# Moving the last z groups and the decay exponents at the start of a chunked state-space scan on eight cores

**Profiler page.** How to read it: one execution, slowest core, us unless ns; L and a number is a source line. 1 busy time by engine, 2 the same in 40 slices (tenths; PEclk the granted TensorE clock), 3 DMA queues, 4 the chain that set the end, 5 groups by cost and what they waited for, 6 DMA issues and landing times.

```text
span 4288.7 us, 50832 instructions; the slowest of 8 cores (4259.7 to 4288.7 us)
## 1 busy us (share of the span) xinstructions
PE 3890.6 (91%) x17396; PEld 1696.4 (40%) x17396; DVE 1748.9 (41%) x2482; ACT 1512.2 (35%) x2192; POOL 405.0 (9%) x533
## 2 busy tenths in 40 slices
PE   7869999998999999999999779999999964657998
PEld 3334433343444444444444334444444421223443
DVE  4887424443111011011111663333333348678555
ACT  2323222313333342342333124444444441433334
POOL 0131111500000000000000000100101000000000
PEclk9979985999999999999999889999999975889999
DMA  7122420148999998998996118889999931445566
GB/s 176 64 64 52 76 50 1 43 106 214 253 244 224 230 239 215 230 240 219 227 228 180 46 39 166 163 172 161 171 160 174 161 60 38 118 121 185 191 206 217
DMA packets 195066, 656.42 MB, mean 153 GB/s; under 512 B 27176, under 2 KB 27496, under 8 KB 194624
## 3 DMA queue, kind: packets, MB, share of 16 engines
q1 hardware_dynamic: 144896, 488.70, 40.1%
q0 software_dynamic: 49920, 164.48, 24.5%
HBM read 740.66 MB, written 25.17 MB: 179 GB/s over the span
## 4 chain that ended last, share of the span: by engine, by line
PE 79%; DVE 9%; DVEq 4%; DMA 3%; issue 3%; ACT 2%; POOLq 0%; ACTq 0%; SPq 0%; POOL 0%
PE pb L637 21%; PE pb L492 19%; PE pb L504 10%; PE pb L741 7%; PE pb L538 7%; PE pb L583 3%; PE pb L926 2%; DVEq L1231 2%; DVE zrun L1200 2%; DMA wu<-wuT 2%; DVE td L1246 1%; PE pb L714 1%; PE pb L711 1%; PE pb L910 1%; PE pb L843 1%
## 5 line engine op out<-in xcount | busy, mean ns | idle before, releaser
L538 PE MATMUL pb<-z,td 128*128 128x512 bf16 x2048 | 494.6, 396 | 19.0 <-DVE tmp L1260 14.5
L492 PE MATMUL pb<-rms,wg 128*128 128x512 bf16 x2048 | 473.1, 385 | 20.8 <-DMA wu<-wuT 13.9
L637 PE MATMUL pb<-xq,tqg 128*128 128x512 bf16 x2048 | 466.0, 381 | 15.1 <-DVE xq L1146 15.1
L1581 ACT ACTIVATE p0w<-p0w 128x1024 f32<-128x1024 f32 x384 | 402.0, 1050 | 177.1 <-DMA p0w<-fgT 77.5
L492 PE MATMUL pb<-rms,wu 128*128 128x512 bf16 x2048 | 462.9, 379 | 0.0
L637 PE MATMUL pb<-xq,tqu 128*128 128x512 bf16 x2048 | 462.9, 379 | 0.0
L504 PE MATMUL pb<-g,wd 128*128 128x512 bf16 x2048 | 445.0, 379 | 0.0
L967 DVE TENSOR_TENSOR g<-stile,pb 128x512 bf16<-128x512 bf16 x128 | 88.0, 687 | 801.6 <-ACT stile L1521 801.6
L538 PEld LDWEIGHTS pb<-z,td 128*128 128x128 bf16 x2048 | 206.7, 101 | 277.3 <-issue 62.5
L492 PEld LDWEIGHTS pb<-rms,wg 128*128 128x128 bf16 x2048 | 202.0, 99 | 272.9 <-issue 40.2
L637 PEld LDWEIGHTS pb<-xq,tqg 128*128 128x128 bf16 x2048 | 201.1, 98 | 259.5 <-issue 20.1
(11 more groups left out here) (243 smaller groups left out, 4047.9 us busy)
## 6 DMA issues: line engine op xcount, KB each, us to landing
fdw<-fdT SPq DMA_DIRECT2D x192, 512.0 KB, 4.7
p0w<-fgT SPq DMA_DIRECT2D x128, 512.0 KB, 16.4
p0w<-fuT SPq DMA_DIRECT2D x128, 512.0 KB, 9.2
p0w<-fdT SPq DMA_DIRECT2D x128, 512.0 KB, 8.8
wt<-fgT SPq DMA_DIRECT2D x128, 512.0 KB, 7.2
wt<-fuT SPq DMA_DIRECT2D x128, 512.0 KB, 8.4
wg<-wgT POOLq DMA_DIRECT2D x64, 512.0 KB, 6.6
wu<-wuT POOLq DMA_DIRECT2D x64, 512.0 KB, 10.0
```

What stands on the lines that cost most here:

```text
L492: i = e.matmul(pb[p + 4 * ni][:, 0:512], b[f"{w}{m % 2}"][:, j * 128:(j + 1) * 128], b["rms2"][:, j * T + n0:j * T + n0 + 512], start=(j = ...
L538: i = e.matmul(pb[4 + g % 2][:, 0:512], b["td"][:, p * 1024 + (j % 8) * 128:p * 1024 + (j % 8) * 128 + 128], b["z8"][:, j * T + n * 512:j ...
L637: i = e.matmul(pb[wi + 2 * ni][:, 0:512], b[f"{tq}{m % 2}"][:, j * 128:(j + 1) * 128], b["xq"][:, j * T + n0:j * T + n0 + 512], start=(j = ...
L1581: e.activation(w, w, AF.Abs, accum_out=col).then_inc(s("p0_act"), 1)
```

**Starting point.**

| what | value |
|---|---|
| time, median of 3 runs | 4288.67 us (4283.4 to 4813.62) |
| the profiled execution, its own time | 4290.25 us |
| its span on the slowest core (core 5) | 4288.7 us |
| TensorE busy in that span | 3890.6 us (91%) |
| VectorE busy | 1748.9 us (41%) |
| ScalarE busy | 1512.2 us (35%) |
| GpSimd busy | 405.0 us (9%) |
| TensorE's share of the chain that ended last | 79% |
| mean granted TensorE clock, cores 0 to 3 / 4 to 7 (median) | 0.940 / 0.935 |

**Computes.**

```python
def _mamba2(hs, in_proj_w, conv_w, conv_b, dt_bias, A_log, D, ssm_norm_w, out_proj_w):
    zxbcdt = hs @ in_proj_w.T
    z, x, Bm, Cm, dt = jnp.split(zxbcdt, ...)
    ...
    def step(h, t):
        dA_t, dt_t, x_t, B_t, C_t = t
        h = h * dA_t[:, :, None, None] + jnp.einsum('bh,bhp,bhn->bhpn', dt_t, x_t, B_t)
        y = jnp.einsum('bhpn,bhn->bhp', h, C_t)
        return (h, y)
    ...
    y = jnp.moveaxis(ys, 0, 1) + D[None, None, :, None] * x
    y = _rmsnorm(y * _silu(z), ssm_norm_w)
    return y @ out_proj_w.T
```

**Patch.** The last four z groups, not two, go to banks 5 and 6, taking turns. The first of them is made before the transposes of chunk 0 (the turn), the second after it, and the last two after the decays of step 0, the B-C product of step 0 and the decays of step 1. In the scan the decays are made two steps ahead, and ScalarE takes their exponents two steps ahead. The waits for the scan's inputs stand behind the turn and the second of the four groups.

```diff
--- before.py
+++ after.py
@@ -689,7 +689,7 @@
         e.wait_ge(s("pexp"), 1)
         e.matmul(pb[4][:, 0:128], b["selpar"][32:64, :], b["pexp"][32:64, :], start=True, stop=True).then_inc(s("P_mm"), 1)
         e.wait_ge(s("P_cp"), 1)
-        for k in range(30):
+        for k in range(28):
             if k:
                 self.tensor_groups(e, zg + k, zg + k + 1)
             if 4 <= k < 20:
@@ -718,7 +718,9 @@
         b, s, pb = self.b, self.s, self.pb
         for g in range(g0, g1):
             kind, k, half, n = GROUPS[g]
-            if g >= 3:
+            if g >= len(GROUPS) - 2:
+                e.wait_ge(s("ip_ev"), g - 1)
+            elif g >= 3:
                 e.wait_ge(s("ip_ev"), g - 2)
             if kind != "dt":
                 e.wait_ge(s("x_nrm"), 32 * half + 16 * (n + 1))
@@ -743,7 +745,7 @@
 
     def bank(self, g):
 
-        return g % 3 if g < len(GROUPS) - 2 else 7 - len(GROUPS) + g
+        return g % 3 if g < len(GROUPS) - 4 else 5 + (g - len(GROUPS)) % 2
 
     def tensor_weights(self, e, half):
 
@@ -795,24 +797,27 @@
     def tensor_scan(self, e):
         b, s, pb = self.b, self.s, self.pb
         last = len(GROUPS)
-        e.wait_ge(s("ip_ev"), last - 2)
+        e.wait_ge(s("H0"), 1)
+        self.tensor_groups(e, last - 4, last - 3)
+        self.tensor_turn(e, 0, 8)
+        self.tensor_groups(e, last - 3, last - 2)
+        e.wait_ge(s("ip_ev"), last - 4)
         e.wait_ge(s("cs_dv"), 32)
         e.wait_ge(s("lfl_ld"), 16 * 24)
         e.wait_ge(s("osel_ld"), 16)
         e.wait_ge(s("wl_sp"), 3)
         e.wait_ge(s("wl3_ld"), 32)
         e.wait_ge(s("bsw_ld"), 32)
-        e.wait_ge(s("H0"), 1)
-        self.tensor_turn(e, 0, 8)
         self.tensor_decay(e, 0)
-        self.tensor_groups(e, last - 2, last - 1)
         self.tensor_bc(e, 0)
-        self.tensor_groups(e, last - 1, last)
+        self.tensor_decay(e, 1)
+        self.tensor_groups(e, last - 2, last)
         rs = 0
         for k in range(64):
             i, g = divmod(k, 8)
+            if k + 2 < 64:
+                self.tensor_decay(e, k + 2)
             if k + 1 < 64:
-                self.tensor_decay(e, k + 1)
                 self.tensor_bc(e, k + 1)
             if g == 2 and i < 7:
                 self.tensor_state(e, i, 0)
@@ -1660,7 +1665,7 @@
                 e.activation(b["Hb0"], b["H"], AF.Identity).then_inc(s("Hb_cp"), 1)
         self.scalar_conv(e, len(UNITS) - 1)
         e.wait_ge(s("lfl_ld"), 16 * 24)
-        self.scalar_groups(e, zg, len(GROUPS) - 2)
+        self.scalar_groups(e, zg, len(GROUPS) - 3)
         self.scalar_scan(e)
 
         e.wait_ge(s("rs_mm"), 16)
@@ -1789,13 +1794,15 @@
     def scalar_scan(self, e):
         b, s, pb = self.b, self.s, self.pb
         self.scalar_turn(e, "xtb0", 8)
+        self.scalar_groups(e, len(GROUPS) - 3, len(GROUPS) - 2)
         self.scalar_exp(e, 0)
+        self.scalar_exp(e, 1)
         self.scalar_groups(e, len(GROUPS) - 2, len(GROUPS))
         rs = 0
         for k in range(64):
             i, g = divmod(k, 8)
-            if k + 1 < 64:
-                self.scalar_exp(e, k + 1)
+            if k + 2 < 64:
+                self.scalar_exp(e, k + 2)
             if g == 6 and i < 7:
                 e.wait_ge(s("sc_h"), 2 * (i + 1))
                 if i:
```

**Forecast.** TensorE was taken to bound the kernel where the change acts. Gains of 1.7 + 1.15 + 0.8 + 1.8 = 5.5 us gave a forecast of 4283 us, with a range from 4260 to 4297 us.

**Outcome.** Run time went down by 0.7%.

The changed kernel takes 4261.82 us (median), against 4288.67 us before. The ratio is 0.993, with a 95% interval from 0.9915 to 0.9944: faster by 0.7%, some 27 us where 5.5 us were forecast.

The account below looks back on a forecast made before the run.

Parts of the forecast that it names:

- That TensorE bounds the stretch: Before and inside the scan TensorE is the bound, so only its idle time or the clock can be won.
- no hole to fill: In the scan at half clock, TensorE busy 19.87 of 20 us: exponents two steps ahead give nothing.
- The 1.15 us wait: At the B-C product of step 2, TensorE no longer waits for table load, exp and gt: 1.15 us won.
- The 1.69 us wait at the turn: At the entry, the turn no longer waits for the eviction of the z group before it: 1.7 us won.
- its clock term: At the entry, a z group slowed to 5.20 us by low clock may win back 1.6 us; half counted, 0.8.
- The steady scan: At full clock, 1.22 of 20 us idle over some 60 us of scan, 3.7 us; half counted, 1.8 us.
- The clock as a risk: In the scan, an earlier fall or longer half clock gives about 4299 us; the opposite could give 10 to 30 us.
- The price that it gave: For the clock staying at 0.50 for 20 us longer, a cost of 10 us.

**Why the prediction was right in direction and wrong in size.**

**The main cause.** The largest part of the gain is TensorE's clock inside the scan, not the length of the waits. In the kernel before, a pause of 1.06 to 1.15 us near the start of the scan (the B-C product of step 2 waiting for a table load, exp and gt) was followed on all eight cores by a fall of the granted clock from 1.00 to 0.50, which lasted 106 to 140 us of a scan of 186 to 199 us. The change removed the pause; three cores then kept 1.00 throughout (scan 145 us), four fell 43 us into the scan, one 8 us into it. In the first half of the scan a chunk (eight of its 64 steps) took 26.1 us at half clock and 17.5 us at full clock, so a microsecond at half clock costs about 0.33 us there. On the slowest cores the time at half clock in the scan went from 140 to 106 us, by this estimate worth 11 of the 18.3 us that the scan gained; as a mean of all cores it went from 123 to 48 us, worth some 25 of 30 us. The Trainium skill, page "TensorE: Matmul & The Clock Gate", Part 1, says that the gate which watches the array's activity has two settings only, half and full, and sets them by how busy the array has been. On the two settings the traces before and after agree, with 0.50 and 1.00 by single microseconds and values between only where a change falls inside one. The recorded busy share, however, does not tell the setting: it was 99.5 of 100 us at 0.50 and 94.3 of 100 us at 1.00.

**That TensorE bounds the stretch.** Right. But "busy 19.87 of 20 us at a clock of 0.50" was read as "no hole to fill". That is the step that failed: the half clock was taken as a given of the scan, in which exponents two steps ahead "give nothing", while those exponents decide how long there is a half clock. With 717 matmuls in 100 us at full clock and 486 at half clock, a busy share of 94% was the faster scan and one of 99% the slower.

**The 1.15 us wait.** Its removal was forecast rightly, but it was priced at its own length, 1.15 us, and the fall behind it at nothing. A pause of 1.14 us put back into the changed kernel, by a wait on one small extra square on ScalarE, moved the ratio to the kernel before from 0.993 to 0.9984 and the profiled span from 4256.5 to 4278.7 us: about 22 us for one pause (the two spans were not taken side by side; the ratios say 0.0054 of 4285 us, 23 us). On the slowest cores 13.8 of these us are in the scan; the mean scan of the eight cores went from 162.0 to 188.4 us.

**The 1.69 us wait at the turn, and its clock term.** The forecast gave it 1.7 + 0.8 us and linked it to a z group of 5.20 us. The link was right: with the wait kept, a z group took 5.30 us; with it gone, 3.62. The clock was back in about 3 us among the z groups behind it, so it stayed cheap: spreading the z groups alone gave a ratio of 0.9981 [0.9949, 1.0013], nothing that can be told. Making the decays and their exponents two steps ahead, with the z groups as before, gave 0.9942 [0.992, 0.9965].

**The steady scan.** It was given 1.8 us, half of the holes at full clock. That term was somewhat small: from the turn of the seventh chunk to the output projection, all at full clock, the slowest core took 43.6 us before and 40.6 us after, 3.0 us less. At half clock, where the forecast had nothing, a chunk went from 26.1 to 25.8 us. With the lead of two kept for four steps only, the ratio was 0.9986, but there the step in which the lead shrank had no decay matmuls to make; TensorE paused in it for 0.41 and 1.14 us, and the clock fell on all cores. Whether one step of lead would by itself lose the clock in the steady scan is not shown.

**The clock as a risk.** The prediction named it ("more than 100 us of the scan run at half clock", 10 to 30 us either way) but gave it no place in the sum; that the time still came near the low end of the stated range is owed to this allowance and not to the sum. The trace had the sign: a 1.15 us pause that ended at 617.9 us and a clock of 0.51 from 618 us on. The price that it gave, 10 us for 20 us more at half clock, was too high for the scan: with chunks of 26.1 and 17.5 us, 20 us at half clock cost about 6.6 us.

**The slowest core.** Not all of the effect reaches the metric. Cores that kept the clock ended at 4213 to 4216 us, the slowest at 4256.5. The five cores that fell later did so at pauses of 0.65 or 0.66 us at the state product, in which TensorE waits for VectorE's H; at the turn it waits for H too, for 0.76 us. With y computed ahead of both, no core fell, all ended between 4207 and 4225 us, and the time was 4225.95 us, ratio 0.9833 [0.9733, 0.9933].

**What stays open.** Of the 32.2 us between the slowest spans, 18.3 are in the scan; 7.7 us came in the gate, up and down projections. There the eight cores took 1437 to 1446 us before and 1429 to 1438 after, but 1434 to 1449 with y moved ahead and 1434 to 1444 with only the exponents two steps ahead. It does not follow the change, and no run explains it. Nor does any run say why the same pause of 0.66 us is followed by a fall on some cores and not on others: in three executions of the changed kernel, cores 0, 2 and 5, then 5 and 6, then 2, 4 and 6 ended at 4211 to 4219 us with a mean clock of at least 0.952.

**What to carry to other kernels.**

Before an engine at 99% busy is called full, look at its granted clock beside its instruction count: at half clock nearly every hole closes, and the share tells little. Where the clock falls, look at the one or two microseconds ahead of the fall for a pause, and price it by the time until the clock comes back (here about a third of that time), not by its own length. Among light matmuls remove also pauses under 1 us, by a longer lead for what feeds the engine or by putting independent work ahead of the wait; dense matmuls right behind a pause make it cheap.

**What the runs showed of the hardware.**

- In a stretch of many small matmuls the clock went from 1.00 to 0.50 at or just behind pauses of TensorE of 0.65 to 1.17 us, and with no pause of over 0.1 us in the scan (y moved ahead) it stayed at 1.00 on all eight cores. The longer pauses, 1.06 to 1.17 us, had a fall behind them on 23 of 24 cores (before, z groups spread alone, pause put back). The short ones did so only sometimes: cores 0, 2 and 5 of the changed kernel passed every such pause at 1.00, with the same program as the others, and all eight cores before passed one of 0.78 or 0.79 us in the scan's second half, behind which two cores fell with the z groups spread alone.
- Once at half clock, the scan did not get back by being busy: TensorE was busy 99.5 of 100 us at 0.50 on all eight cores before. In the kernels before and after, no core returned ahead of the first 128x512 f32 matmul of the row sums in the scan's second half (first one at 717 to 725 us before, clock back at about 720 to 758 us). Whether they bring it back was not tried.
- Where the clock fell ahead of the dense bf16 z groups (behind the 1.69 us pause, five cores before and seven with the exponents alone), it was back in about 3 us.
- A third granted clock, 0.81, stood on two cores of one profile only (z groups spread alone), for 161 us twice, outside the scan.
